# Flamingo block on one core: the residual is kept unscaled and scaled in place in the expert stage, and query-norm powers are taken two batches at a time

## The diff under test

DVE writes the unscaled residual to `res` itself, and the ring `x1s` with its wait goes. The token variance and its power are taken in one column instead of two. POOL makes scale and bias for four batches at once with five operations, after expert 4 of each group, and ACT scales `res` in place during experts 12 to 15. The statistics, variances and powers of the query norm are taken for two batches at once, in every second step. The constants of the two-column variance go.

```diff
         st1 = ring("st1_", [S, 6])
-        mv1 = ring("mv1_", [S, 2])
-        rs1 = ring("rs1_", [S, 2])
+        mv1 = sb("mv1", [S, B, 2])
+        rs1 = sb("rs1", [S, 2, B])
         qf = ring("qf", [S, D])
...
         att = ring("att", [S, H, DH])
-        x1s = ring("x1s", [S, D])
         st2 = ring("st2_", [S, 6])
-        mv2 = ring("mv2_", [S, 2])
-        v2 = ring("v2_", [S, 2])
-        rs2 = ring("rs2_", [S, 2])
-        rescale = ring("rescale", [S, 2])
+        mv2 = sb("mv2", [S, B, 2])
+        rs2 = sb("rs2", [S, 2, B])
+        ln2 = sb("ln2", [S, 2, B])
+        rescale = sb("rescale", [S, 3, B])
         xn = ring("xn", [S, D])
...
-            def query_scale(b, par):
-                pool.wait_ge(var1_ready, b + 1)
-                nc.gpsimd.tensor_tensor(rs1[par][:, 1:2], rs1[par][:, 0:1], neg_half[:, 0:1], ALU.pow).then_inc(rs1_ready, 1)
-            def norms(b, par):
+            def query_scales(pair):
+                r = slice(2 * pair, 2 * pair + 2)
+                pool.wait_ge(var1_ready, pair + 1)
+                nc.gpsimd.tensor_tensor(rs1[:, 1, r], rs1[:, 0, r], neg_half[:, 0:2], ALU.pow).then_inc(rs1_ready, 1)
+            def norms(b):
...
                 pool.wait_ge(var2_ready, b + 1)
-                nc.gpsimd.tensor_tensor(rs2[par][:, :], v2[par][:, :], neg_half[:, :], ALU.pow).then_inc(rs2_ready, 1)
-            def rescaling(b, par):
-                count = value(pool, b + 1)
-                pool.wait_ge(tg_ready, 1)
-                pool.wait_ge(rs2_ready, count)
-                nc.gpsimd.tensor_scalar(rescale[par][:, 0:1], rs2[par][:, 0:1], tg[:, 1:2], 1.0, ALU.mult, ALU.add)
-                nc.gpsimd.tensor_scalar(rescale[par][:, 1:2], mv2[par][:, 0:1], rs2[par][:, 0:1], neg_tg[:, :],
-                                        ALU.mult, ALU.mult).then_inc(rescale_ready, 1)
+                nc.gpsimd.tensor_tensor(rs2[:, 1, b:b + 1], rs2[:, 0, b:b + 1], neg_half[:, 0:1], ALU.pow).then_inc(rs2_ready, 1)
+            def rescaling(n):
+                r = slice(GROUP * n, GROUP * n + GROUP)
+                steps = 3 * n
+                nc.gpsimd.tensor_scalar(ln2[:, 0, r], mv2[:, r, 1], EPS, None, ALU.add).then_inc(ln2_step, 1)
+                pool.wait_ge(ln2_step, steps + 1)
+                nc.gpsimd.tensor_tensor(ln2[:, 1, r], ln2[:, 0, r], neg_half[:, :], ALU.pow).then_inc(ln2_step, 1)
+                pool.wait_ge(ln2_step, steps + 2)
+                nc.gpsimd.tensor_scalar(rescale[:, 0, r], ln2[:, 1, r], tg[:, 1:2], 1.0, ALU.mult, ALU.add)
+                nc.gpsimd.tensor_tensor(rescale[:, 2, r], ln2[:, 1, r], mv2[:, r, 0], ALU.mult).then_inc(ln2_step, 1)
+                pool.wait_ge(ln2_step, steps + 3)
+                nc.gpsimd.tensor_scalar(rescale[:, 1, r], rescale[:, 2, r], neg_tg[:, :], None, ALU.mult).then_inc(rescale_ready, 1)
...
                                         pattern=[[-1, E], [0, I]], channel_multiplier=1).then_inc(sel_step, 1)
-            query_scale(2, 0)
+            query_scales(1)
...
                 if exists(-2):
-                    norms(b - 2, par)
+                    norms(b - 2)
                 for i in range(NB):
...
                         query_lo(b + 2, par)
-                    if i == 1 and exists(-2):
-                        rescaling(b - 2, par)
                     if i == 2 and exists(-3):
                         tokens_lo(b - 3, 1 - par)
-                    if i == 2 and exists(3):
-                        query_scale(b + 3, 1 - par)
+                    if i == 2 and b % 2 == 0 and exists(5):
+                        query_scales(b // 2 + 2)
                 if at_step(b, B + 1):
...
                         expert_lo(e + EARLY_EXPERTS)
+                    if e == 4:
+                        if first:
+                            pool.wait_ge(tg_ready, 1)
+                            pool.wait_ge(mv2_ready, B)
+                        rescaling(n)
...
-            def residual(b, par):
-                act.wait_ge(rescale_ready, b + 1)
-                nc.scalar.activation(res[:, at(b)], x1s[par][:, :], ACT.Identity, scale=rescale[par][:, 0:1],
-                                     bias=rescale[par][:, 1:2]).then_inc(res_ready, 1)
+            def residual(b):
+                act.wait_ge(rescale_ready, b // GROUP + 1)
+                nc.scalar.activation(res[:, at(b)], res[:, at(b)], ACT.Identity, scale=rescale[:, 0, b:b + 1],
+                                     bias=rescale[:, 1, b:b + 1]).then_inc(res_ready, 1)
...
                         tokens(b - 3, 1 - par)
-                    if i == 3 and exists(-2):
-                        residual(b - 2, par)
                 if at_step(b, B):
...
                         expert_hi(e + EARLY_EXPERTS)
+                    if E - GROUP <= e:
+                        if e == E - GROUP and first:
+                            act.wait_ge(xn_ready, B)
+                        residual(n * GROUP + e - (E - GROUP))
...
                 dve.wait_ge(st1_ready, count)
-                nc.vector.bn_aggr(mv1[par][:, :], st1[par][:, :]).then_inc(mv1_ready, 1)
-            def query_variance(b, par):
-                dve.wait_ge(mv1_ready, b + 1)
-                nc.vector.tensor_scalar(rs1[par][:, 0:1], mv1[par][:, 1:2], EPS, float(DH), ALU.add, ALU.mult).then_inc(var1_ready, 1)
+                nc.vector.bn_aggr(mv1[:, b, :], st1[par][:, :]).then_inc(mv1_ready, 1)
+            def query_variances(pair):
+                r = slice(2 * pair, 2 * pair + 2)
+                dve.wait_ge(mv1_ready, r.stop)
+                nc.vector.tensor_scalar(rs1[:, 0, r], mv1[:, r, 1], EPS, float(DH), ALU.add, ALU.mult).then_inc(var1_ready, 1)
...
             def normalise(b, par):
-                dve.wait_ge(rs1_ready, b + 1)
+                dve.wait_ge(rs1_ready, b // 2 + 1)
                 if not early(b, 2):
                     dve.wait_ge(q_ready, b - 1)
-                nc.vector.tensor_scalar(qf[par][:, :], xall[:, at(b)], mv1[par][:, 0:1], rs1[par][:, 1:2],
+                nc.vector.tensor_scalar(qf[par][:, :], xall[:, at(b)], mv1[:, b, 0:1], rs1[:, 1, b:b + 1],
                                         ALU.subtract, ALU.mult).then_inc(qf_ready, 1)
...
                 dve.wait_ge(att_ready, b + 1)
-                if not early(b, 2):
-                    dve.wait_ge(res_ready, b - 1)
-                nc.vector.scalar_tensor_tensor(x1s[par][:, :], att[par][:, :, :].rearrange("p h d -> p (h d)"), tg[:, 0:1],
+                nc.vector.scalar_tensor_tensor(res[:, at(b)], att[par][:, :, :].rearrange("p h d -> p (h d)"), tg[:, 0:1],
                                                xall[:, at(b)], ALU.mult, ALU.add).then_inc(x1_ready, 1)
...
                 dve.wait_ge(x1_ready, b + 1)
-                nc.vector.bn_stats(st2[par][:, :], x1s[par][:, :]).then_inc(st2_ready, 1)
+                nc.vector.bn_stats(st2[par][:, :], res[:, at(b)]).then_inc(st2_ready, 1)
...
                 dve.wait_ge(st2_ready, count)
-                nc.vector.bn_aggr(mv2[par][:, :], st2[par][:, :]).then_inc(mv2_ready, 1)
+                nc.vector.bn_aggr(mv2[:, b, :], st2[par][:, :]).then_inc(mv2_ready, 1)
...
                 dve.wait_ge(mv2_ready, b + 1)
-                nc.vector.scalar_tensor_tensor(v2[par][:, :], var_scale[:, :], mv2[par][:, 1:2], var_shift[:, :], ALU.mult,
-                                               ALU.add).then_inc(var2_ready, 1)
+                nc.vector.tensor_scalar(rs2[:, 0, b:b + 1], mv2[:, b, 1:2], 1.0 + EPS, EPS * EPS, ALU.mult,
+                                        ALU.add).then_inc(var2_ready, 1)
...
                     dve.wait_ge(xnT_done, b - 1)
-                nc.vector.tensor_scalar(xn[par][:, :], x1s[par][:, :], mv2[par][:, 0:1], rs2[par][:, 1:2],
+                nc.vector.tensor_scalar(xn[par][:, :], res[:, at(b)], mv2[:, b, 0:1], rs2[:, 1, b:b + 1],
                                         ALU.subtract, ALU.mult).then_inc(xn_ready, 1)
...
                     statistics(2, 1, 0)
+                    statistics(3, 1, 1)
                 if i == 2:
                     moments(2, 0)
+                    moments(3, 1)
             shift_rows(0, 0)
-            query_variance(2, 0)
+            query_variances(1)
             evacuate_q2(0, 0)
...
                     maxima(b + 1, 1 - par, 2)
-                if exists(3):
-                    statistics(b + 3, half + 1 + par, 1 - par)
+                if par == 0 and exists(5):
+                    for k in (4, 5):
+                        statistics(b + k, (b + k) // 2, k % 2)
                 if exists(1):
...
                     shift_rows(b + 1, 1 - par)
-                if exists(3):
-                    moments(b + 3, 1 - par)
+                if par == 0 and exists(5):
+                    for k in (4, 5):
+                        moments(b + k, k % 2)
                 if exists(0):
                     values_lo(b, par)
-                if exists(3):
```

(21 more changed lines are left out.)

## The computation

```python
def reference(x, ctx, seq_len, g_xattn, g_ffn, b, norm_scale, wg, bg, w1, b1, w2, b2):
    q = layernorm(x)                              # 16 x 128 x 128
    k, v = split(ctx, 2, axis=2)                  # 16 heads of width 8
    logits = einsum('bhqd,bhkd->bhqk', heads(q) * 8 ** -0.5, heads(k)) + b
    weights = softmax(logits masked by seq_len)
    x = x + tanh(g_xattn) * (weights @ heads(v))
    f = layernorm(x)
    xn = f * rsqrt(mean(f * f) + 1e-5) * norm_scale
    gates = softmax of the top 4 of (xn @ wg + bg), 16 experts
    h = xn @ w1[e] + b1[e];  a = min(h[::2], 7);  c = clip(h[1::2], -7, 7)
    y[e] = (a * sigmoid(1.702 * a) * (c + 1)) @ w2[e] + b2[e]
    return x + tanh(g_ffn) * (f + sum_e gates[e] * y[e])
```

## The kernel as it stood

| | |
|---|---|
| time, median of 3 (lowest to highest) | 307.22 us (307.19 to 307.27) |
| profiled execution: its time, its span | 307.19 us, 305.4 us |
| granted TensorE clock, mean | 0.995 |
| busy, share of the span | PE 86%, DVE 87%, ACT 69%, POOL 68% |
| busy in 60 to 90 us (attention), of 30.00 us | PE 27.63, DVE 26.92, ACT 27.17, POOL 27.96 |
| busy in 190 to 230 us (experts), of 40.00 us | PE 40.00, DVE 37.48, ACT 23.50, POOL 21.40 |

### Its profile

One profiled execution on the slowest core, in us unless ns is written; L12 is line 12 of the kernel. 1 busy time (PEld: TensorE's weight loads), 2 busy tenths in 40 slices (PEclk: granted clock), 3 DMA queues, 4 the chain that ended last, 5 costly groups with the idle time before them and its releaser, 6 DMA issues.

```text
span 305.4 us, 6443 instructions
## 1 busy us (share of the span) xinstructions
PE 261.7 (86%) x2202; PEld 161.5 (53%) x2202; DVE 266.1 (87%) x664; ACT 210.6 (69%) x426; POOL 208.2 (68%) x252
## 2 busy tenths in 40 slices
PE   0578889999998999773669999999999999999992
PEld 0357777777777777662323434444444444444440
DVE  5678888889999998879599999989998999989990
ACT  3478889999998999862688986645555465655641
POOL 2977889999998999875627876555554545454551
PEclk9999999999999999999999999999999999999998
DMA  3559500000000000000000000001000010001001
GB/s 76 164 155 298 145 3 1 3 2 2 0 2 4 2 0 2 2 4 0 0 0 4 0 0 2 0 0 36 2 0 0 0 36 0 0 3 34 0 3 34
DMA packets 10448, 7.81 MB, mean 26 GB/s; under 512 B 1664, under 2 KB 9904, under 8 KB 10416
## 3 DMA queue, kind: packets, MB, share of 16 engines
q1 hardware_dynamic: 9840, 7.39, 8.5%
q10 hardware_dynamic: 576, 0.01, 0.1%
HBM read 6.35 MB, written 1.05 MB: 24 GB/s over the span
## 4 chain that ended last, share of the span: by engine, by line
PE 57%; DVE 28%; issue 8%; POOL 4%; DMA 1%; ACT 1%; POOLq 0%; DVEq 0%
PE bank L956 11%; PE bank L958 10%; PE bank L957 10%; PE bank L840 5%; DVE mx L569 5%; PE bank L829 4%; PE bank L861 4%; PE bank L979 3%; DVE bank L796 3%; DVE x1s L596 3%; PE bank L850 3%; DVE gated L800 3%; PE bank L876 2%; DVE att L588 2%; PE bank L877 2%
## 5 line engine op out<-in xcount | busy, mean ns | idle before, releaser
L362 POOL TENSOR_TENSOR hidl<-hid,hidh 128x512 f16<-128x512 f32 x64 | 74.1, 1158 | 65.7 <-ACT hidh L490 65.7
L306 POOL TENSOR_TENSOR probl<-prob,probh 128x512 f16<-128x512 f32 x64 | 75.5, 1182 | 1.9 <-ACT prob L408 1.9
L504 ACT ACTIVATE silu<-bank,b1a 128x512 f32<-128x512 f32 x64 | 43.7, 683 | 40.3 <-PE bank L958 40.2
L796 DVE TENSOR_SCALAR bank<-bank,b1b 128x512 f32<-128x512 f32 x64 | 48.3, 754 | 6.0 <-PE bank L958 3.7
L956 PE MATMUL bank<-xh,w1h 128*128 128x512 f16 x128 | 49.0, 382 | 3.1 <-DVE hid L805 2.5
L408 ACT ACTIVATE probh<-bank 128x512 f16<-128x512 f32 x64 | 38.1, 595 | 17.2 <-PE bank L861 17.2
L957 PE MATMUL bank<-xh,w1l 128*128 128x512 f16 x128 | 48.8, 381 | 0.0
L958 PE MATMUL bank<-xl,w1h 128*128 128x512 f16 x128 | 48.8, 381 | 0.0
L490 ACT ACTIVATE hidh<-hid 128x512 f16<-128x512 f32 x64 | 40.2, 629 | 12.1 <-DVE hid L805 11.3
L805 DVE SCALAR_TENSOR_TENSOR hid<-bank,gated 128x512 f32<-128x512 f32 x64 | 44.2, 691 | 2.2
L840 PE MATMUL bank<-kqT 27*128 27x128 f16 x256 | 35.4, 305 | 11.8 <-DVE mx L569 10.7
(11 more groups left out here) (124 smaller groups left out, 541.4 us busy)
## 6 DMA issues: line engine op xcount, KB each, us to landing
call<-in_ctx_dram SPq DMA_DIRECT2D x16, 128.0 KB, 2.2
w1f<-in_L_ffn_w_dram SPq DMA_DIRECT2D x1, 2048.0 KB, 9.6
xall<-in_x_dram SPq DMA_DIRECT2D x16, 64.0 KB, 2.1
out_dram<-outb SPq DMA_DIRECT2D x4, 256.0 KB, 2.3
b2r<-in_L_ffn_b_dram SPq DMA_DIRECT2D x2, 8.0 KB, 3.0
len_i<-in_itok_Bx_dram ACTq DMA_DIRECT2D x1, 8.0 KB, 3.0
kb<-in_L_xattn_b_dram ACTq DMA_DIRECT2D x1, 0.5 KB, 3.1
gx<-in_g_xattn_dram ACTq DMA_DIRECT2D x1, 0.5 KB, 4.0
```

The source lines that it names most:

```text
L306: nc.gpsimd.tensor_tensor(probl[par][:, i, :, :], prob[par][:, i, :, :], probh[par][:, i, :, :], ALU.subtract).then_inc(lo_ready, 1)
L362: nc.gpsimd.tensor_tensor(hidl[e % HID_SLOTS][:, :], hid[e % 2][:, :], hidh[e % HID_SLOTS][:, :], ALU.subtract).then_inc(hidl_ready, 1)
L796: nc.vector.tensor_scalar(p_hb[par][:, :], p_hb[par][:, :], b1b[:, e:e + 1], W_SCALE * (1.0 - LIMIT), ALU.add, ALU.max).then_inc(lin_ready, 1)
```

## Expected

The attention stage was taken as bound by waits through DVE and TensorE, POOL acting through DVE. 1.1 + 0.3 - 0.52 = 0.9 us a step over some ten steps, about 8 us slower; predicted 314.0 us, range 301.5 to 321.0.

## On the chip

Change in run time: +5.3%.

The changed kernel takes 323.41 us (323.35 to 323.52) against 307.25 us for the kernel before on the same chip: 16.2 us slower, ratio 1.0527 with a 95% interval of 1.0512 to 1.0542. Its profiled execution took 323.43 us.

A forecast was written before the change was run, and what follows sets the result against it.

The forecast's parts named there:

- The first subtraction: Attention stage, POOL: starts about 0.23 us sooner, 0.1 us ahead of DVE's key remainder, which then waits for its end.
- The forecast price: Attention stage, DVE: the key remainder waits for the end of POOL's first subtraction, 1.1 us a step.
- The waits behind it: Attention stage, DVE: token normalisation and shifted rows fall into the next subtractions as well, an estimated 0.3 us a step.
- Taking the rescaling from POOL: Attention stage: takes 0.64 us per batch from POOL, helping its last subtraction end before the query normalisation.
- The query normalisation: Attention stage, DVE: no longer meets POOL's last subtraction of a step, took 0.85 instead of 0.33 us, gains 0.52 us a step.
- The sum: Attention stage: 1.1 + 0.3 - 0.52 = 0.9 us a step, over some ten steps, about 8 us slower.
- The expert stage: POOL, idle over 1 us per expert, takes the moved work for at most 0.5 us, in the first group.

## Review

### Why the direction was right and the size wrong

The main cause: the change makes POOL faster in the attention stage, and its 128x512 subtractions then start ahead of DVE operations that used to run before them. The key remainder (`kst`, the low part of the keys), the token normalisation and the shifted rows (two operations of 128x16 on the maxima), when they come second, are held until the subtraction ends, and DVE is on the chain that sets the end. From the fifth key remainder to the sixteenth the steps took 85.39 us before (33.07 to 118.46) and 98.73 us after (34.71 to 133.44), 1.2 us more for each step. Two runs show the two halves: with the one-column token norm as the only change the kernel took 316.56 us against 307.35, with the moved residual as the only change 313.57, together 9.2 + 6.2 = 15.4 of the 16.2 us. How the 0.8 us left come about, with the paired query norm as the third part, no run shows. One run shows that it is the time and not the work: with the one-column token norm and the moved residual kept, the query norm taken batch by batch as before, and idle POOL operations in the two places from which work had gone, the kernel took 307.87 us against 307.39.

- The first subtraction was forecast to start 0.23 us sooner after the token variance and to hold the key remainder. Right: it started 0.22 us sooner (0.74 instead of 0.96 us), and the remainder went from 0.34 to 1.27 us in nearly every step. The forecast price, 1.1 us a step, was 0.93 where it waited: it was the time to the subtraction's end, and the 0.34 us that the remainder takes anyway was not taken off. In the mean of all batches it was 0.74, since some already waited and some met nothing.
- The waits behind it, of the token normalisation and the shifted rows, were put at an estimated 0.3 us a step, 3 us over the ten steps of the forecast. That term was the one that was mis-sized: the token normalisation rose from 0.604 to 0.890 us and the second shifted row from 0.283 to 0.631, together 0.63 us for each batch, 10.1 us over 16.
- Taking the rescaling from POOL was counted as pure gain. This step was wrong. Its two operations of one column, 0.58 us together (82.25 to 82.83 in one step), were the gap between the second and the third subtraction in which DVE's shifted rows ran. With the gap gone, and nothing else of the change, the first shifted row took 0.947 us instead of 0.255 and the kernel 6.2 us more, 0.8 us of it in the expert stage. In the full change it is the second shifted row that is held, in 7 of the 16 batches.
- The query normalisation was to gain 0.52 us a step. It lost its wait, but the mean over all batches had been 0.673 and not 0.85 us, so the gain was 0.28 us. A gain that was not forecast, 0.13 us a batch, came from the residual.
- The sum was taken over some ten steps. The key remainder's new wait stands in 13 of the 16 batches, the token normalisation's longer one in 12. Ten steps of 0.88 us are also 8.8 us, while the forecast time of 314.0 us lies only 6.8 us above the time before. By the group means over 16 batches the remainder, the token normalisation and the second shifted row, less the gains of the query normalisation and the residual, make 15.4 us on DVE, and the expert stage starts 15.45 us late. That the two agree so closely is partly chance, as 0.9 us of the delay is there before anything is held: the first query normalisation starts at 7.70 us instead of 6.79.
- The expert stage was to cost at most 0.5 us, in its first group. It costs 0.76 us there (15.45 to 16.21 us late): POOL takes 2.4 us for one rescaling of four batches, with ACT's and DVE's weight preparation behind it.
- The pairing of the query norm was not given a price. It delays the start of the fifth key remainder by 1.6 us, 0.9 of it as the first query normalisation waits for the power of two batches, and it moves the last subtraction of each second step. With the moved residual and a two-column token norm the two cancel: 313.33 us with the pairing, 313.57 without, and the intervals overlap. With the one-column token norm, the moved residual and three idle operations in each step the pairing gains 1.8 us: 310.51 with it, 312.33 without. What it is worth in the changed kernel itself no run shows.
- The range reached to 321.0 us and missed the time by 2.4 us; the 7 us by which the waits behind the key remainder were put too low are more than that.

On this lock the Trainium skill agrees: "SBUF — State Buffer", section "Who interferes with whom", says that the two engines contend only for a shared port pair, an exclusive lock: a DVE instruction with two inputs in SBUF contends with a GpSimd instruction that reads SBUF, and one in a 2-port mode contends too, where whichever issues first keeps the pair for the whole instruction and the other fully blocks. The 1.27 us of the key remainder, which reads two tensors from SBUF, beside a subtraction of 1.15 show that. The maxima, which DVE reads from PSUM, took 680 ns in the mean before and 679 after, with subtractions beside them in both.

### What to carry to other kernels

An engine that only waits for the bottleneck can still set its pace, by where in time its long instructions fall; before work is taken from it, read on the timeline what runs in the gaps that this work made. A test of such a cause is to put the time back without the work: if idle operations restore the old time, it was the place and not the cost. And a margin of 0.13 us between two engines' starts, the same in step after step, is a dependency that no semaphore states: make it one, or give the held operation another place.

### What the runs showed of the hardware

Which of the two wins can't be read from the starts of their records alone. In the traces here an operation of DVE whose record starts 0.13 us ahead of the subtraction's ran in its usual time (79.41 before 79.54, 0.34 us); one that starts 0.02 us ahead was held all the same (85.41 before 85.43, 1.25 us). Between the two both happen: in the kernel before, the value remainder that starts 0.10 us ahead took 0.29 us (82.70 before 82.80), and in the changed kernel a query normalisation that starts 0.09 us ahead took 1.32 us (24.87 before 24.96).

A held operation ends shortly after the subtraction, not at its end: the key remainder 0.15 us behind it (80.58 after 80.43), the shifted row 0.06 us (78.31 after 78.25).

POOL operations of one column didn't hold DVE as the wide ones do. In the kernel before, the second shifted row started at 82.52, 0.03 us after a rescaling operation of 0.34 us, and took 0.23 us: it was done at 82.75, ahead of that operation's end at 82.83. Not every DVE operation on SBUF is held by a wide one either: the statistics of the query norm, on one 128x128 tensor in SBUF, took 0.28 us inside a subtraction (81.38, subtraction 81.12 to 82.26). The hold does fall on some operations with one tensor operand: the first shifted row, 128x16 from one tensor, took 1.16 us beside a subtraction when the moved residual was the only change.

POOL's power takes 0.54 us for one column, 0.71 for two and 1.04 for four: some 0.17 us a column on 0.37 fixed, by an estimate from these three. Taking several batches at once saves the fixed part.
